# Layer 2's first projections between layer 1's last steps; a new order of work within a step; later weight splits

### What does this kernel compute?

```python
# x: 8 samples x 128 tokens x 512; context: the same shape; 32 heads of 128, 8 key/value heads (8 groups of 4 heads)
q, k, v = split(x @ w_qkv)                         # layer 1: self-attention with a distance bias
p = softmax(q @ k.T * 128 ** -0.5 + bias)
x = layernorm(x + (p @ v) @ w_o)
q = rms_norm(x @ Wq, q_norm_w)                     # layer 2: attention over context and x (256 keys)
kv = concatenate([context, x], axis=1)
k, v = rms_norm(kv @ Wk, k_norm_w), kv @ Wv
x = layernorm(x + (softmax(q @ k.T / sqrt(128)) @ v) @ Wo)
x = layernorm(x + ffn(x))                          # layer 3: silu(gate) * up, then down, each with a low-rank part
```

### What does the change do?

- Steps -3, -2 and -1 of layer 2 move from behind step 64 of layer 1 to behind its steps 61, 62 and 63; in them Q stands in front of KV. Layer 2's queries and values change places in QH and QL for it, and several buffers are no longer shared.
- In a step of layer 1 TensorE did scores, PV, Q, key transpose, KV, output. It now does scores, Q, PV, key transpose, KV, output. ScalarE rounds the PV result (OH) after the exponentials and no longer before them, and VectorE takes its low part (OL) after the inverse sums, no longer right behind the maximum. High and low new values move from the front of a step to its end.
- The output projection takes heads 2, 3, 0, 1, and the splits of its weight follow that order.
- In layer 2 the low parts of the query weight move from the end of step b = 4 to step b = 5, behind the maximum. The KV weight's and output weight's splits move as well.
- The multiplication of the layer norm moves from VectorE to GpSimd, and the context is loaded two pieces at a time.

The diff, cut to its core (the last block but one is VectorE's new step, the last GpSimd's layer norm):

```diff
 
 
-FIRST_CROSS = {STEPS: (-3, -2, -1)}
+CROSS = {STEPS - 3: -3, STEPS - 2: -2, STEPS - 1: -1}
 NORM_TURN = ({STEPS - 4 + i: i for i in range(6)}, {0: 6, 1: 7})
 BY_PE = STEPS - 3
 AHEAD = (2, 3)
+O_ORDER = (2, 3, 0, 1)
 FF_EARLY = {STEPS: (0, 1)}
 FF_LATE = {STEPS: (2, 3), STEPS + 1: (4, 5)}
 FF_XS = {STEPS - 2: (0, 1), STEPS - 1: (2, 3), STEPS: (4, 5), STEPS + 1: (6,), STEPS + 2: (7,)}
...
-        values = [(VH, VL), tuple(v[:, 1].rearrange("p h n -> p (h n)").rearrange("p (v j d) -> p v j d", v=B, j=2) for v in (QH, QL))]
+        values = [(VH, VL), tuple(v[:, 0].rearrange("p h n -> p (h n)").rearrange("p (v j d) -> p v j d", v=B, j=2) for v in (QH, QL))]
...
-            return v[:, 0, :, (b % 4) * S:(b % 4 + 1) * S]
+            return v[:, 1, :, (b % 4) * S:(b % 4 + 1) * S]
...
-        def steps(eng, step, last):
+        def steps(eng, first, second, last):
 
 
             for s in range(-4, B):
-                step(0, s // B, s % B)
+                first(s // B, s % B)
             with eng.Fori(1, G - 1) as g:
                 for b in range(B):
-                    step(0, g, b)
+                    first(g, b)
             for s in range(STEPS - B, STEPS + 2):
-                step(0, s // B, s % B)
-                for early in FIRST_CROSS.get(s, ()):
-                    step(1, -1, B + early)
+                first(s // B, s % B)
+                if s in CROSS:
+                    second(-1, B + CROSS[s])
             for s in range(0, B):
-                step(1, 0, s)
+                second(0, s)
             with eng.Fori(1, G - 1) as g:
                 for b in range(B):
-                    step(1, g, b)
+                    second(g, b)
             for s in range(STEPS - B, last):
-                step(1, s // B, s % B)
+                second(s // B, s % B)
 
         def refills(a, g):
 
...
-                for h in range(HPG):
+                for n, h in enumerate(O_ORDER):
                     if b == 2:
                         pe.wait_ge(dve_wo if h < 2 else pool_wo, 2 * (g + G * a) + h % 2 + 1)
                     tok = slice(h * S, (h + 1) * S)
                     for i, (l, r) in enumerate(parts(OH[:, par, tok], OL[:, par, tok], woH[:, h], woL[:, h])):
-                        mm = pe.matmul(ps[:, B_Y, :], l, r, start=h == 0 and i == 0, stop=h == HPG - 1 and i == 2)
+                        mm = pe.matmul(ps[:, B_Y, :], l, r, start=n == 0 and i == 0, stop=n == HPG - 1 and i == 2)
+                    if b == 1 and n == 1:
+                        mm.then_inc(o_part, 1)
                 mm.then_inc(o_done[a], 1)
 
             def turn_norm(b):
...
                                    start=c == 0, stop=c == NC - 1)
                 mm.then_inc(lora_done, 1)
 
-            def step(a, g, b):
-                s = B * g + b
-                tail = a == 1 and peeled(g) and s >= STEPS
+            def first(g, b):
+                s = B * g + b
+                early_kv = peeled(g) and s == -2
                 if live(g, b, 0):
-                    scores(a, g, b)
-                if tail and live(g, b, -2):
-                    project_out(a, g, b)
-                if a == 1 and peeled(g) and BY_PE < s <= STEPS:
-                    turn_probs(s - 1)
-                if a == 1 and live(g, b, 3):
-                    project_kv(1, g, b)
-                if by_dma(a, g, b, -2):
-                    weigh_values(a, s - 2, b - 2)
-                if a == 1 and live(g, b, 3):
-                    project_q_heads(g, b)
-                early_kv = a == 0 and peeled(g) and s == -2
+                    scores(0, g, b)
                 if early_kv:
                     project_kv(0, g, b)
-                if a == 0 and q_live(0, g, b):
+                if q_live(0, g, b):
                     project_q(g, b)
-                if peeled(g) and s in NORM_TURN[a]:
-                    turn_norm(NORM_TURN[a][s])
-                if a == 0 and live(g, b, 1):
+                if live(g, b, -2):
+                    weigh_values(0, s - 2, b - 2)
+                if live(g, b, 1):
                     turn_keys(g, b)
-                if a == 1 and peeled(g):
+                if live(g, b, 2) and not early_kv:
+                    project_kv(0, g, b)
+                if peeled(g) and s in NORM_TURN[0]:
+                    turn_norm(NORM_TURN[0][s])
+                if live(g, b, -2):
+                    project_out(0, g, b)
+
+            def second(g, b):
+                s = B * g + b
+                tail = peeled(g) and s >= STEPS
+                if live(g, b, 0):
+                    scores(1, g, b)
+                if tail and live(g, b, -2):
+                    project_out(1, g, b)
+                if peeled(g) and BY_PE < s <= STEPS:
+                    turn_probs(s - 1)
+                if live(g, b, 3) and not (peeled(g) and s < 0):
+                    project_kv(1, g, b)
+                if by_dma(1, g, b, -2):
+                    weigh_values(1, s - 2, b - 2)
+                if live(g, b, 3):
+                    project_q_heads(g, b)
+                if live(g, b, 3) and peeled(g) and s < 0:
+                    project_kv(1, g, b)
+                if peeled(g) and s in NORM_TURN[1]:
+                    turn_norm(NORM_TURN[1][s])
+                if peeled(g):
                     for c in FF_EARLY.get(s, ()):
                         turn_x2(c)
-                if a == 0 and live(g, b, 2) and not early_kv:
-                    project_kv(0, g, b)
                 if live(g, b, -2) and not tail:
-                    project_out(a, g, b)
-                if a == 1 and peeled(g) and by_pe(1, s - 1):
+                    project_out(1, g, b)
+                if peeled(g) and by_pe(1, s - 1):
...
-            def split_wo(w):
+            def split_wo(a, g):
+                w = g + G * a
                 act.wait_ge(in_o, 16 * (w + 1))
-                for h in range(HPG):
+                need(act, o_part, w)
+                for h in O_ORDER:
+                    if h == O_ORDER[2]:
+                        need(act, o_done[a], B * g)
+                        if a == 1 and peeled(g) and g == 0:
+                            act.wait_ge(o_done[0], STEPS)
                     high(woH[:, h], rawko[:, h * D:(h + 1) * D]).then_inc(act_wo, 1)
 
...
-                    act.wait_ge(sc_done[0], STEPS)
+                    act.wait_ge(sc_done[0], STEPS - 4)
+                    act.wait_ge(kt_done, STEPS - 1)
+                if a == 1 and isinstance(s, int) and s == 1:
+                    act.wait_ge(kt_done, STEPS)
...
-                        act.wait_ge(pt_done, s - BY_PE)
+                    act.wait_ge(dve_max[0], s + 1)
+                    need(act, dve_tp[0], s)
                     for h in range(HPG):
...
+                    x.then_inc(act_exp[0], 1)
+                if live(g, b, -2):
+                    high_outputs(0, s - 2, b - 2)
+                if live(g, b, 1):
                     act.wait_ge(kt_done, s + 2)
                     need(act, sc_done[0], s)
                     high(KHL[:, (b + 1) % 2, 0, 0:S], ps[:, B_T, 0:S]).then_inc(act_k[0], 1)
-                if by_dma(a, g, b, -1):
-                    high_probs(a, s - 1)
-                if a == 0 and q_live(a, g, b):
+                if q_live(0, g, b):
                     _, half, m = q_block(g, b)
                     act.wait_ge(q_done[0], s + 5)
                     high(QH[:, half, m], ps[:, q_bank(g, b), :], SCALE).then_inc(act_q[0], 1)
-                if a == 1 and live(g, b, 3):
+                if live(g, b, 2):
+                    high_new_values(0, s + 2, b + 2)
+                if live(g, b, -1):
+                    high_probs(0, s - 1)
+                if peeled(g) and s in NORM_TURN[0]:
+                    take_norm(NORM_TURN[0][s])
+                if b == 5 and live(g, b, 0):
+                    split_wkv(g + 1)
+                if b < 4 and refills(0, g):
+                    split_wq(g + 1, b)
+                if b == 1 and live(g, b, 0):
+                    split_wo(0, g)
+                if last and b < NC:
+                    for n in range(2):
+                        act.wait_ge(in_c[n], 16 * (b + 1))
+                        high(cH[:, b, n * HALF:(n + 1) * HALF], rawc[:, n]).then_inc(act_c, 1)
...
+            def first(g, b):
+                s = B * g + b
                 if live(g, b, 0):
...
+                if b == 2 and live(g, b, 0):
+                    split_wo(g)
+                if live(g, b, 0):
                     inverse_sums(0, s)
+                if live(g, b, -2):
+                    low_outputs(0, s - 2, b - 2)
+                if live(g, b, 1):
...
+                if live(g, b, 0):
+                    turn_blocks_p(0, g, b)
+                if live(g, b, 2):
+                    low_new_values(0, s + 2, b + 2)
+                if live(g, b, -1):
+                    low_probs(0, s - 1)
+                if peeled(g) and s in NORM_TURN[0]:
```

(197 more changed lines are left out.)

283 lines of the change are left out of this document (91 added, 192 removed).

### Where does the old version spend its time?

How to read it: one execution, slowest core, us unless ns; L and a number is a source line. 1 busy time by engine, 2 the same in 40 slices (tenths; PEclk the granted TensorE clock), 3 DMA queues, 4 the chain that set the end, 5 groups by cost and what they waited for, 6 DMA issues and landing times.

```text
span 1486.8 us, 25664 instructions
## 1 busy us (share of the span) xinstructions
PE 1404.5 (94%) x7746; PEld 1199.4 (81%) x7746; DVE 1070.2 (72%) x1887; ACT 846.8 (57%) x2881; POOL 571.2 (38%) x898
## 2 busy tenths in 40 slices
PE   8999999999999997889999999999999999996898
PEld 6888888888888885778888888888888888884666
DVE  5767777777777777567677776777767777785877
ACT  4544555454545454466676666666667676664552
POOL 1313232323323244344354444544444444442454
PEclk9999999999999999999999999999999999998999
DMA  6233323333333343365766757667566675654001
GB/s 233 79 114 85 115 80 118 85 106 85 106 92 102 90 133 99 104 191 138 209 182 180 205 157 215 178 193 202 161 202 187 194 206 158 177 163 153 22 1 57
DMA packets 156424, 206.42 MB, mean 139 GB/s; under 512 B 17627, under 2 KB 114395, under 8 KB 154163
## 3 DMA queue, kind: packets, MB, share of 16 engines
q1 hardware_dynamic: 156339, 205.51, 46.8%
HBM read 129.42 MB, written 76.02 MB: 138 GB/s over the span
## 4 chain that ended last, share of the span: by engine, by line
PE 44%; issue 26%; DVE 12%; POOL 9%; ACT 5%; DMA 2%; SPq 1%; POOLq 0%; DVEq 0%; ACTq 0%
PE ps L594 12%; PE ps L519 10%; PE ps L479 9%; POOL pr L1314 6%; PE ps L579 5%; PE ps L553 5%; ACT pr L837 2%; PE ps L699 2%; POOL pr L1312 2%; DVE nmax L1114 1%; POOL wqL L1291 1%; DVE wqL L972 1%; POOL woL L1291 1%; DVE OL L972 1%; DMA rawq<-in_wq 1%
## 5 line engine op out<-in xcount | busy, mean ns | idle before, releaser
L1312 POOL TENSOR_TENSOR pr<-pr,rsum 128x128 f32<-128x128 f32 (+1 forms) x128 | 69.2, 541 | 699.5 <-DVE rsum L1040 699.5
L594 PE MATMUL ps<-woH,OH 128*128 128x512 f32 x512 | 209.3, 409 | 47.8 <-DVE OL L972 41.9
L837 ACT ACTIVATE pr<-ps,nbias,qsc 128x256 f32<-128x256 f32 x256 | 141.2, 562 | 121.1 <-DVE nbias L1119 120.5
L734 ACT ACTIVATE OH<-ps 128x512 fp32r<-128x512 f32 x128 | 76.8, 600 | 226.9 <-PE ps L579 225.9
L594 PE MATMUL ps<-woL,OH 128*128 128x512 f32 x512 | 205.7, 402 | 0.0
L594 PE MATMUL ps<-woH,OL 128*128 128x512 f32 x512 | 204.5, 399 | 0.0
L1314 POOL TENSOR_SCALAR pr<-pr,rsum 128x128 f32<-128x128 f32 (+1 forms) x384 | 182.5, 491 | 0.0
L594 PEld LDWEIGHTS ps<-woH,OH 128*128 128x128 f32 x512 | 99.2, 194 | 77.1 <-DVE OL L972 48.1
L1069 DVE STREAM_TRANSPOSE pT<-pr 128x512 f32<-128x512 f32 (+1 forms) x125 | 121.1, 969 | 55.8 <-POOL pr L1314 54.7
L519 PE MATMUL ps<-wkH,xH 128*128 128x256 f32 x512 | 150.0, 293 | 4.0 <-DVE wkL L972 2.6
L972 DVE TENSOR_TENSOR PL<-PT,PH 128x512 fp32r<-128x512 f32 x186 | 122.9, 687 | 33.7 <-ACT PH L734 33.7
(11 more groups left out here) (170 smaller groups left out, 4185.1 us busy)
## 6 DMA issues: line engine op xcount, KB each, us to landing
turned_p<-pT SPq DMA_DIRECT2D x244, 128.0 KB, 2.3
PT<-turned_p SPq DMA_DIRECT2D x61, 512.0 KB, 3.6
turned_qk<-qkT SPq DMA_DIRECT2D x256, 96.0 KB, 2.0
QKt<-turned_qk SPq DMA_DIRECT2D x64, 384.0 KB, 3.5
rawq<-in_wq SPq DMA_DIRECT2D x64, 256.0 KB, 3.4
rawko<-in_wo SPq DMA_DIRECT2D x16, 1024.0 KB, 6.9
turned_p<-pT SPq DMA_DIRECT2D x256, 64.0 KB, 1.8
PT<-turned_p SPq DMA_DIRECT2D x64, 256.0 KB, 2.7
```

The lines of the kernel that those rows point to most:

```text
L594: mm = pe.matmul(ps[:, B_Y, :], l, r, start=h == 0 and i == 0, stop=h == HPG - 1 and i == 2)
L734: return act.activation(out, src, ACT.Copy, scale=scale)
L837: x = act.activation(pr[:, h, :].rearrange("p (j k r) -> p k j r", j=2, k=4), keys, ACT.Exp, bias=nbias[:, h:h + 1], scale=qsc[:, b % 2, h ...
L1312: pool.tensor_tensor(pr[:, 0, 0:n], pr[:, 0, 0:n], rsum[:, 0:1].to_broadcast([P, n]), ALU.mult)
```

### What were the times without the change?

| | before |
|---|---|
| time, median of 3 | 1489.47 us |
| profiled execution, its own time | 1488.66 us |
| its span | 1486.8 us |
| PE busy | 1404.5 us (94%) |
| PEld busy | 1199.4 us (81%) |
| DVE busy | 1070.2 us (72%) |
| ACT busy | 846.8 us (57%) |
| POOL busy | 571.2 us (38%) |
| chain that ended last | PE 44%, issue 26%, DVE 12%, POOL 9%, ACT 5%, DMA 2% |

### Faster or slower?

Change in run time: +0.83%.

The changed kernel took 1500.36 us (median of 4 runs, 1498.72 to 1502.22), beside 1489.06 us for the kernel before on the same chip (median of 4; the 1489.47 us above is that of three of these runs): a ratio of 1.0083 (95% interval 1.0066 to 1.0100), 0.8% slower.

The account below looks back on a forecast made before the run. TensorE was taken to bound both attention layers. The terms gave 1489.5 - 11 - 10 - 10 + 15 = 1473.5 us, and 9 us more for splits delaying OL gave 1483 us, range 1464 to 1504.

Parts of the forecast that it names:

- Layer 1's steps: Layer 1, new order: OL about 0.3 us after TensorE wants it, in some 60 steps, 15 us lost.
- waits for split weights and queries: Layer 1: TensorE's single waits for split weights, and like waits for the queries, mostly go, about 10 us won.
- weight splits at the end of a step: Layer 1: VectorE splits delay OL about 0.3 us each, three or four steps a group, eight groups, 9 us lost.
- Layer 2: Layer 2: query weight's low parts behind the maximum hide under the exponentials, ending output projection's OL waits, 11 us won.
- Between the layers: Between the layers: spread early projections and earlier output weight split win 10 us, part clock; the OL wait stays.
- The prediction's strongest way to slower: Layer 1: OL late 0.4 us or more every step, 40 us lost, kernel about 1500 us; slower by over 0.3%: 0.34.

### Why was the prediction wrong?

**The main cause.** The prediction had 1483 us, a gain of 6; measured were 1500.4 us, a loss of 11. The changed kernel is slower because OL, the low part of the weighed values (PV) that the output projection of layer 1 needs, is made too late in each step. The change moved PV behind Q on TensorE, its high part OH behind the exponentials on ScalarE and OL behind the inverse sums on VectorE. With these three put back and all else of the change kept, the kernel took 1479.2 us instead of 1500.4, less than the 1489.1 of the kernel before. With the early steps of layer 2 moved back as well, the same three edits were worth 17.4 us (1508.9 to 1491.5). Which of the three weighs most was not measured.

**Layer 1's steps: the mechanism was right, the size too large.** The prediction took the end of the exponentials from the timeline, put OH and OL behind it and found OL 0.3 us later than TensorE wants it. The trace shows the projection 6.15 us behind the scores instead of 5.88, which is 0.27 us. The chain of work that decides the time, in the changed kernel, shows what this makes of a step (start in us, length in us, engine, tile and line; L597 is the output projection):

```profile
323.96 0.70 DVE nmax L1152
324.68 1.34 ACT pr L846 x7
...
326.24 0.58 ACT OH L752
326.85 0.70 DVE OL L1014
327.59 3.03 PE ps L597 x12
...
331.53 0.70 DVE sc_b L1148
332.26 0.70 DVE sc_b L1150
332.98 0.70 DVE nmax L1152
```

Maximum, exponentials, OH, OL, output projection, the next scores, bias and the next maximum now follow one another without a gap of note, and the ring takes 9.02 us (323.96 to 332.98). So nearly every step takes 9.0 us, but for the last of a group, which the bias holds up (below). Before, the steps took from 8.5 to 10.1 us, the longest where the output weight is split; with the old order put back six of eight took 8.2 to 8.8 us and one, with a split of the query weight on VectorE, 10.5. The new order loses time in the short steps and hides the split in the long one.

Of the whole layer the prediction took 15 + 9 us lost and 10 us won, net 14. The waits for split weights and queries that it had going (10.7 us from 100 to 526 us) did go. In groups 0 to 6, 8.4 us were lost. Putting the old order back gave 8.9 us there (511.8 to 502.9), and 5.1 us when the early steps of layer 2 were moved back too (511.4 to 506.3). But 5.2 us of the loss went with a load that the prediction did not have (below), without which 3.2 us were lost; that the net came near its size is in part luck. The weight splits at the end of a step, which the prediction charged with 9 us, show as 0.1 us in one step of eight and not in the others. The Trainium skill, "PSUM — Partial Sum Buffer", section "Engine vs sequencer instructions", says that the queues of ScalarE, VectorE and GpSimd are strict FIFO; the traces agree, with OH at 417.96 us only as the last exponential ends, although PV was done 0.3 us before that (417.66 us).

**Layer 2: right.** The prediction had 11 us won by taking the query weight's low parts behind the maximum. Measured were 8.7 us between the first and the last maximum. The 13.0 us of TensorE's waits for OL are gone, and 6.3 us of waits for the output weight's low part came instead. No run put this edit back by itself, so that it brought the 8.7 us is read from the waits and not shown by a run.

**Between the layers: the failed step.** Of the stretch from the first maximum of layer 1's last group to layer 2's first, the prediction said "I count 10 us won, part of it clock", right behind the remark that "the OL wait itself stays, as OL now comes later in those steps". It put no price on that later OL. Measured were 15.8 us lost (103.8 to 119.6 us), an error of 26 us, larger than the whole miss of 17 us; with the old order of PV, OH and OL put back, 12.0 of them came back (107.6 us). Layer 1's last four steps have no Q projection, so between the scores and the output projection TensorE has PV, the key transpose and at most one KV. In the kernel before it already waited for OL in each of them (0.7 to 3.7 us), so whatever OL comes later is added to a wait. The prediction's own figures put OL from 304.06 to 306.38 us, 2.3 us later; in four steps that makes an estimate of 9 us lost, before any loss of clock. Measured were waits of 3.3, 3.3, 6.2 and 6.4 us in these steps, against 1.4, 2.0, 4.0 and 4.1 us with the old order put back, 7.7 us more, and a granted clock of 0.89 over the stretch against 0.94 (0.98 in the kernel before). The timeline of the changed kernel shows the longest wait (QH and QL hold the new values of layer 2 in the first two lines):

```profile
619.24 0.38 ACT L752 ACTIVATE QH<-ps 128x256 fp32r<-128x256 f32 x1 [9.75 <-PE ps L522]
...
620.45 0.42 DVE L1014 TENSOR_TENSOR QL<-ps,QH 128x256 fp32r<-128x256 f32 x1 [4.92 <-ACT kn L819]
...
622.22 0.45 DVE L1119 STREAM_TRANSPOSE qkT<-kn 128x256 f32<-128x256 f32 x1 [0.73 <-POOL kn L1405]
...
624.00 0.69 DVE L1152 TENSOR_REDUCE nmax<-sc_b 128x4 f32<-128x512 f32 x1
...
626.88 0.69 DVE L1014 TENSOR_TENSOR OL<-ps,OH 128x512 fp32r<-128x512 f32 x1 [0.30 <-ACT OH L752]
...
627.63 0.80 PE L597 MATMUL ps<-woH,OH 128*128 128x512 f32 x1 [6.37 <-DVE OL L1014]
```

VectorE first waits 4.92 us for the early step's new values, turns its queries and keys, and only then takes the bias, the maximum and, behind the exponentials, OL. TensorE stands still for 6.37 us. With OL right behind the maximum the longest such wait was 4.1 us, 2.3 us less. What is left of the stretch against the 103.8 us of the kernel before is small: with KV in front of Q again it was 105.5 us, and with the early steps moved back as well 103.7 us.

**The second loss was not in the prediction.** In the early steps the change puts Q in front of KV. VectorE and ScalarE still take KV's new values before Q's transpose and its sums of squares, so where such steps follow one another the next Q waits 3.63 us for them. With the three steps behind step 64 and the old order of PV, OH and OL, this cost 12.7 us (1491.5 us with Q in front, 1478.8 with KV in front), and 15.0 us of the stretch between the layers in the profiled executions. Between layer 1's steps, where TensorE did not wait for the sums, KV in front took 3.7 us less (1479.2 to 1475.5), 2.1 of them in the stretch; the ratios to the kernel before, 0.994 and 0.990, have intervals that just touch. So in the changed kernel this is likely a small part of the loss (KV in front was not run with the late OL), and the early placement hid a cost that the change itself had brought. With KV in front the placement by itself gained 3.3 us (1478.8 to 1475.5, ratios with overlapping intervals), but none of it between the layers, where it took 1.8 us more (103.7 to 105.5 us): that it gains anything is not shown.

**A third one, 6 us.** The load of the output weight moved one step forward, in front of the bias load. VectorE then waited for the bias at the start of each of six groups, 6.8 us in all (100 to 535 us). With the weight's load put back behind the bias these waits were gone and the kernel took 1494.1 us instead of 1500.4. This was run with the new order of PV, OH and OL only. The Trainium skill, "DMA: Bandwidth & Descriptors", section "Queues, rings and completion order", says that each DMA engine consumes the descriptors of one ring in ring order. The landing times agree, 8.2 us for the bias behind the megabyte and 3.6 us in front of it.

**The other side.** The prediction's strongest way to slower named OL late by 0.4 us in every step, and 1500 us. The time came out, and late OL was the cause, but the way to it did not: it had layer 1 lose 40 us in its ordinary steps, and groups 0 to 6 lost 8.4, while over half of what the late OL cost (12.0 of 20.9 us with the early placement, 9.7 of 14.8 without it) was paid in the one stretch between the layers. A slower kernel had a chance of 0.34, and deserved more, since the prediction's own sum left no slack in a step of layer 1 and named the later OL between the layers without a price.

### What carries over to other kernels?

When a reorder moves an eviction behind a longer operation of the same engine, count its slack in every kind of step, and first in the steps that have the least work on the bound engine: where that engine already waits for the eviction, up to the whole shift (2.3 us here) is added to the wait, though a full step may only lose its slack. When two producers change places on one engine (here Q and KV), their consumers have to change places too; otherwise the one that is done first lies there and holds its buffer. And moving a large load one step earlier can delay a small one that stands behind it on the same queue.

### What did the runs show of the hardware that was not expected?

Long pauses of TensorE cost twice. After 3.6 us without a matmul, the next Q projection ran at a granted clock of 0.50 (1.2 of 2.4 GHz) and took 5.25 us from its first matmul to KV's (617.73 to 622.98 us), where the one before it took 2.72 us (608.34 to 611.06) at 1.00. In the changed kernel the output projection behind the 6.37 us wait ran at 0.50 as well. The windows show both levels there: the wait, then the projection.

```profile
621.00:627.60 6.60, 0.26 (x3) 0.02 (x1) 3.76 (x7) 4.08 (x19) 3.02 (x6) 0.87 0.26 62
627.60:632.00 4.40, 4.37 (x10) 3.51 (x11) 1.89 (x3) 1.17 (x3) 0.51 (x2) 0.50 0.25 60
```

It took 5.22 us (627.63 to 632.85) for twelve matmuls that take 2.86 us at full clock behind a short wait (410.30 to 413.16 us). So this wait of 6.4 us cost 8.7. The kernel before has it too, but less: behind its wait of 3.74 us the granted clock was 0.65 over the next 2.8 us (586.2 to 589 us), and behind one of 2.52 us it was 1.00 (595.4 to 598 us). In each of these places the order of the work made the pause first, and the clock fell behind it, so it adds to the loss and is no separate cause.
